# A decoder layer on one core: VectorE's order, one normalisation moved to ScalarE, and evenly cut causal chunks

## Chip, cores, metric

One core of a Trainium2 chip runs the whole layer as one program. The metric is device time in microseconds, the median of several executions; one more execution is taken with the hardware profiler.

## What is computed

Four batches of 2048 rows of 512, everything in float32: causal self-attention with ALiBi, cross-attention with 16 heads to 154 context rows, and a mixture of eight small experts, each with a residual and a normalisation. Cut to what matters here:

```python
scores = einsum('bqe,bke->bqk', x @ W_qk, x) * SCALE + (kpos - qpos) * slope   # causal
x = layernorm(x + softmax(scores) @ (x @ W_v.T))
x = layernorm(x + xattn(ctx, ctx, x, mask))              # x2: softmax over 154 keys, 16 heads
V = x @ Wv.T + bv
s = ln(V @ Wg.T + bg) + sigmoid(alpha) * ln(norms(V @ Wp.T))   # 8 gates per row
w = softmax(top2(s))
delta = sum_e w_e * (silu(V @ W1[e].T + b1[e]) @ W2[e].T + b2[e])
x = layernorm(x + V + delta)
```

## The kernel before

Products are made exact enough by splitting each factor in a high and a low part and adding three matmuls (`product`, lines 55 to 57). ScalarE writes the high part out of PSUM, VectorE the low part; only then is the PSUM bank free.

**Self-attention** (`attention_part`) goes over 16 query tiles of 128 rows per batch. Query tile `i` has `(i + 1) * 128` keys, cut in chunks of 512 with one PSUM bank each; `NCH[i]` is their number. For each chunk TensorE makes 4 x 3 matmuls, and VectorE adds the bias and takes the chunk's maximum in one instruction (L605).

**The rest** (`post_part`) goes over 16 groups of 4 tiles. Four stages work on different groups in one pass: Q (queries and the first scores, group `q`), A (cross-attention, `a`), M (output product, x2, gate, `m`) and F (mixture, `f`). A table, `SCHEDULE`, gives the order in which every engine walks its steps; each engine takes from it those steps in which it has work. Thirteen passes are a hardware loop; a pass has eight rows, one for each of the eight sets of eight heads' scores. The last two groups (M and F, then F alone) follow orders of their own (`LAST`).

Steps that matter here:

- `scores.n`: TensorE, then on VectorE eight masked maxima (L1228) and the shift (L1231); `exps.n.0/1` are ScalarE's eight exponentials (L1152); `norm.n` is VectorE's reciprocal (L1237) and GpSimd's product with it (L958); `pT.n.0/1/2` are TensorE's transposes (L1062, L1066) and ScalarE's copies out.
- `x1T.t`, `x2T.t`, `hT.t`: four or three transposes (L1018), ScalarE's high part (L1126), VectorE's low part (L1209). All transposes take turns in two PSUM banks, so each waits for the one before the last to be copied out.
- `wo.t`, then `wa.t`: the output product, on VectorE the residual (L1250), statistics (L1252, L1255), on GpSimd `spread_a`, `rstd_a` (L980, L983). `x2.t` is VectorE's normalisation (L1219).
- `gate.t`, `ga.t`: gate product and bias. `tanh` (ScalarE, L1183) and `moments` (VectorE, L1276 to L1284; GpSimd, L987) close a group's gate. In the next pass `ranks` (VectorE, L1291 to L1308) gives `s_rel` and the ranks, `gate_exp` (ScalarE, L1187) the exponentials, and `weigh` (VectorE, L1316 to L1328) the two weights and the weighted hidden rows `post_hid`, which hT.0 turns.
- `oT.c`: the attention's output, high part on ScalarE (L1157), low part on VectorE (L1242).
- `xq.c`, `qe.c`: queries of the next group and ScalarE's copy of them (L1166).

All product banks (xq, pv, wo, gate, yv) take turns in two more PSUM banks.

Of the kernel before, what the change touches and what calls it, by code (L numbers as in the profile page):

```python
# [113 lines left out]

# [1344 lines left out]
```

## Time and profile before

| | |
|---|---|
| median of 3 runs | 2869.9 us (2864.54 to 2870.21) |
| the profiled execution | 2868.87 us, span 2867.4 us |
| busy: TensorE, VectorE, ScalarE, GpSimd | 91%, 48%, 40%, 25% of the span |
| one pass of the loop of `post_part` | 92.2 us, 13 passes |
| HBM traffic | 46 GB/s over the span |

A busy share is an average over stages: self-attention ends near 1300 us, the loop runs from about 1500 to 2700. What a change is worth is read from the stretch in which it acts, and there from which wait ends last. A row of a timeline gives start, duration, engine, line and operation; the bracket is the idle time of that engine before it and what ended it. "issue" there is time in which the engine waited for nothing that the profile shows.

### The profile page before, as it was taken

The numbers are of one execution on the slowest core, as the hardware profiler recorded it, in microseconds if no ns is written. First come the engines' busy times: TensorE is split into PE (matmuls) and PEld (weight loads), VectorE is DVE, ScalarE is ACT, GpSimd is POOL, SyncE is SP. The second block draws the span as 40 slices with busy tenths as digits, with TensorE's granted clock in tenths as the row PEclk, the third lists the DMA queues.
The fourth block names the chain that finished last, engine by engine and source line by source line (L and its number), as shares of the span: only waits on it lengthen the run. The fifth ranks groups of instructions, "written<-read, shape, count | busy, mean of one in ns | idle before, by whom it ended". The sixth has DMA issues, their size and how long they took to land.

```text
span 2867.4 us, 45174 instructions
## 1 busy us (share of the span) xinstructions
PE 2599.6 (91%) x14248; PEld 2036.1 (71%) x14248; DVE 1377.7 (48%) x4767; ACT 1149.9 (40%) x3427; POOL 720.3 (25%) x948
## 2 busy tenths in 40 slices
PE   8999999999999999995788889988998889988886
PEld 4878887887888887884466667666676667666665
DVE  1433344333433343333356565565656565566653
ACT  1322222222322232123665556555655556555541
POOL 2110011100110011001233344433443344433432
PEclk9999999999999999997799999999999999999998
DMA  3310011101110020022111111101111111101100
GB/s 135 107 41 27 23 60 57 32 26 49 56 40 26 30 78 31 25 78 69 28 43 44 32 54 50 42 30 50 57 43 41 35 54 50 42 30 49 43 23 30
DMA packets 59859, 133.41 MB, mean 47 GB/s; under 512 B 7587, under 2 KB 10788, under 8 KB 59685
## 3 DMA queue, kind: packets, MB, share of 16 engines
q1 hardware_dynamic: 43172, 77.01, 8.7%
q0 software_dynamic: 16512, 54.38, 5.4%
q8 instruction: 72, 1.18, 0.2%
q14 instruction: 103, 0.84, 0.1%
HBM read 93.78 MB, written 37.59 MB: 46 GB/s over the span
## 4 chain that ended last, share of the span: by engine, by line
PE 23%; DVE 14%; ACT 10%; issue 6%; POOL 0%; DMA 0%; DVEq 0%; SPq 0%; ACTq 0%; POOLq 0%
ACT post_probs L1152 7%; PE p_mmp L55 5%; PE p_mmp L56 5%; PE p_mmp L57 5%; DVE post_probs L1228 3%; PE p_trp L1018 3%; PE p_scores L1051 2%; PE p_trp L1062 1%; ACT post_oT_hi L1157 1%; DVE post_oT_lo L1242 1%; DVE post_stats L1252 1%; DVE post_x L1250 1%; PE p_trp L1066 1%; DVE post_weight L1319 1%; DVE post_hT_lo L1209 1%
## 5 line engine op out<-in xcount | busy, mean ns | idle before, releaser
L1152 ACT ACTIVATE post_probs<-post_probs,post_shift 128x154 f32<-128x154 f32 x1024 | 419.1, 411 | 185.8 <-DVE post_shift L1231 173.7
L958 POOL TENSOR_TENSOR post_probs<-post_probs,post_inv_sum 128x1024 f32<-128x1024 f32 x128 | 242.9, 1898 | 506.9 <-DVE post_inv_sum L1237 506.1
L530 ACT ACTIVATE attn_pT_hi<-a_trp 128x512 fp32r<-128x512 f32 (+3 forms) x160 | 85.1, 532 | 554.9 <-PE a_trp L457 554.9
L1228 DVE CUSTOM_DVE_ANT_0 post_probs<-p_scores,post_mask_row 128x154 f32<-128x154 f32 x1024 | 255.7, 313 | 96.2 <-PE p_scores L1051 73.3
L55 PE MATMUL scores<-attn_xT_hi,attn_qT_lo 128*128 128x512 f32 (+3 forms) x640 | 230.9, 361 | 7.3 <-issue 4.8
L57 PE MATMUL scores<-attn_xT_hi,attn_qT_hi 128*128 128x512 f32 (+3 forms) x640 | 232.2, 363 | 0.0
L56 PE MATMUL scores<-attn_xT_lo,attn_qT_hi 128*128 128x512 f32 (+3 forms) x640 | 231.7, 362 | 0.0
L55 PE MATMUL a_mmp<-attn_v_hi,attn_pT_lo 128*128 128x512 f32 x544 | 222.6, 409 | 1.8 <-DVE attn_pT_lo L597 1.8
L57 PE MATMUL a_mmp<-attn_v_hi,attn_pT_hi 128*128 128x512 f32 x544 | 213.3, 392 | 0.0
L56 PE MATMUL a_mmp<-attn_v_lo,attn_pT_hi 128*128 128x512 f32 x544 | 212.2, 390 | 0.0
L605 DVE CUSTOM_DVE_ANT_0 attn_probs<-scores,attn_alibi 128x512 f32<-128x512 f32 (+3 forms) x160 | 97.8, 612 | 228.7 <-PE scores L57 223.0
L1152 ACT ACTIVATION_READ_ACCUMULATOR post_probs<-post_probs,post_shift 128x1 f32 x1024 | 191.3, 187 | 0.0
L1062 PEld LDWEIGHTS p_trp<-ident,post_probs 128*128 128x128 f32 x1024 | 119.9, 142 | 68.9 <-issue 38.6
L1018 PE MATMUL p_trp<-ident,post_x 128*128 128x128 f32 x512 | 99.4, 327 | 66.9 <-ACT post_pT L1142 41.6
L1062 PE MATMUL p_trp<-ident,post_probs 128*128 128x128 f32 x1024 | 137.9, 276 | 23.1 <-DVE post_x1T_lo L1209 17.9
L597 DVE TENSOR_TENSOR attn_pT_lo<-a_trp,attn_pT_hi 128x512 fp32r<-128x512 f32 (+3 forms) x160 | 97.1, 607 | 128.6 <-ACT attn_pT_hi L530 127.3
L380 POOL DMA_DIRECT2D x<-attn_res x64 | 37.5, 586 | 473.0 <-DVE attn_res L627 454.0
L55 PEld LDWEIGHTS scores<-attn_xT_hi,attn_qT_lo 128*128 128x128 f32 x640 | 120.6, 188 | 27.6 <-issue 8.3
L1142 ACT ACTIVATE post_pT<-p_trp 128x512 f32<-128x512 f32 x256 | 135.6, 580 | 3.1 <-PE p_trp L1062 3.1
L1018 PEld LDWEIGHTS p_trp<-ident,post_x 128*128 128x128 f32 x512 | 65.7, 163 | 98.9 <-issue 42.6
L56 PEld LDWEIGHTS scores<-attn_xT_lo,attn_qT_hi 128*128 128x128 f32 x640 | 120.7, 189 | 19.2
L57 PEld LDWEIGHTS scores<-attn_xT_hi,attn_qT_hi 128*128 128x128 f32 x640 | 120.9, 189 | 17.4
(221 smaller groups left out, 6219.6 us busy)
## 6 DMA issues: line engine op xcount, KB each, us to landing
attn_x_in<-xT_tiles_in SPq DMA_DIRECT2D x64, 256.0 KB, 2.7
attn_res<-x_rows_in POOLq DMA_DIRECT2D x64, 256.0 KB, 2.9
x<-attn_res POOLq DMA_DIRECT2D x64, 256.0 KB, 2.4
post_x<-x SPq DMA_DIRECT2D x16, 1024.0 KB, 5.3
post_x_res<-x SPq DMA_DIRECT2D x64, 256.0 KB, 2.6
result<-post_y POOLq DMA_DIRECT2D x64, 256.0 KB, 2.4
post_kT<-ctx_kT SPq DMA_DIRECT2D x16, 308.0 KB, 3.5
post_vm<-ctx_vm SPq DMA_DIRECT2D x16, 256.0 KB, 2.7
```

The lines of the kernel that those rows point to most:

```text
L55: pe.matmul(out, ll, rh, start=start, stop=False, skip_group_check=skip)
L56: pe.matmul(out, lh, rl, start=False, stop=False, skip_group_check=skip)
L57: return pe.matmul(out, lh, rh, start=False, stop=stop, skip_group_check=skip)
L530: act.activation(pT[m % 2][0][:, 0:w], trp[bank_of("tr", kind, key)][:, 0:w], ACT.Copy) \
L597: dve.tensor_tensor(pT_lo[:, 0:w], trp[k][:, 0:w], pT_hi[:, 0:w].bitcast(F32), ALU.subtract).then_inc(tr_free[k], 1)
L605: dve.tensor_tensor_reduce(probs[i % 2][:, k * 512:k * 512 + w], scores[k][:, 0:w], bias[:, at:at + w], 1.0, CUT, ALU.add, ALU.max, chunk_ ...
L958: pool.tensor_tensor(main, main, inverse.broadcast_to([P, HALF, P]), ALU.mult) \
L1018: last = pe.transpose(out[:, c * P:(c + 1) * P], src[:, c * P:(c + 1) * P], ident[:])
L1062: last = pe.transpose(out[:, r * P:(r + 1) * P], probs[at % 2][:, 4 * k + r, 0:P], ident[:])
L1142: act.activation(pT[:, 0:4, t * P:(t + 1) * P], trp[k][:].rearrange("p (r n) -> p r n", r=4), ACT.Copy).then_inc(tr_free[k], 1)
L1152: act.activation(head, head, ACT.Exp, bias=shift[:, at % 2, j:j + 1], scale=float(DH) ** -0.5, accum_out=row_sum[:, at % 2, j:j + 1]).then ...
L1228: dve.tensor_tensor_reduce(probs[n % 2][:, j, :], scores[:, j % 4, at:at + CTX], mask_row[:], 1.0, CUT, ALU.add, ALU.max, row_max[:, j:j + ...
```

## The change

- **Chunks.** `scored(i, k)` gives start and width of a chunk. Where the last chunk would be 128 wide (query tiles 4, 8 and 12) the last two are now 384 and 256, not 512 and 128.
- **Order.** ranks, gate_exp and weigh stand further ahead in the pass; x2, wa.2 and wa.3 further back; in the last row gate.3 changes places with xq.2, and tanh and moments stand ahead of oT.3. The first product of weigh, `(tanh + 1) * h`, is a step of its own, `silu`, in the pass before.
- **x2.** The normalisation is ScalarE's: `x2 * rstd + offset`. GpSimd works out the offset, with two more operations for each tile. No table load is added.

```diff
+    def scored(i, k):
+        last, single = NCH[i] - 1, i % 4 == 0 and i > 0
+        start = 512 * k - (P if single and k == last else 0)
+        end = min(512 * (k + 1) - (P if single and k == last - 1 else 0), (i + 1) * P)
+        return start, end - start
...
     SCHEDULE = """
-        pT.0.0 pT.0.1 xq.3 norm.1 qe.3 pT.0.2 scores.2 x1T.0 wo.0 exps.2.0 wa.0 wo.1 exps.2.1 wa.1 x2.0 ranks gate_exp split.0
+        pT.0.0 pT.0.1 xq.3 norm.1 qe.3 ranks pT.0.2 scores.2 x1T.0 wo.0 gate_exp exps.2.0 wa.0 wo.1 exps.2.1 wa.1 split.0
...
+                        pool.tensor_tensor(minus_mean[:, t:t + 1], mo_a[:, t, 0:1], minus_one[:], ALU.mult) \
+                            .then_inc(minus_mean_ready, 1)
+                        pool.wait_ge(rstd_a_ready, m * T + t + 1)
+                        pool.wait_ge(minus_mean_ready, m * T + t + 1)
+                        pool.tensor_tensor(offset_a[:, t:t + 1], minus_mean[:, t:t + 1], rstd_a[:, t:t + 1], ALU.mult) \
+                            .then_inc(offset_a_ready, 1)
...
+                    elif what == "x2":
+                        act.wait_ge(offset_a_ready, m * T + at + 1)
+                        act.activation(x2[:, at, :], x2[:, at, :], ACT.Identity, bias=offset_a[:, at:at + 1],
+                                       scale=rstd_a[:, at:at + 1]).then_inc(x2_ready, 1)
...
-                def finish_x2(t):
-                    dve.wait_ge(rstd_a_ready, m * T + t + 1)
-                    layernorm(x2[:, t, :], mo_a[:, t, 0:1], rstd_a[:, t:t + 1]).then_inc(x2_ready, 1)
...
+                def activate_hidden():
+                    dve.wait_ge(tanh_ready, m + 1)
+                    h = hid[:, :, 0:E * INNER]
+                    dve.scalar_tensor_tensor(h, h, 1.0, gate[:, :, E + E * PV:GW], ALU.add, ALU.mult).then_inc(silu_ready, 1)
...
-                    dve.wait_ge(tanh_ready, f + 1)
+                    dve.wait_ge(silu_ready, f + 1)
...
-                    chain_f.link(dve.scalar_tensor_tensor(h, h, 1.0, gate[:, :, E + E * PV:GW],
-                                                          ALU.add, ALU.mult), f)
```

How VectorE's instructions stand at the start of the loop body, before (`post_x` is x2 here, `post_both` the first of the ranks, `post_rank` with `post_s_exp` the first of weigh):

```order
L1237 RECIPROCAL post_inv_sum<-post_row_sum 128x8
...
L1228 ISA post_probs,post_row_max<-p_scores,post_mask_row 128x154
...
L1209 TENSOR_TENSOR post_x1T_lo<-p_trp,post_x1T_hi 128x4x128
...
L1250 TENSOR_TENSOR post_x<-p_mmp,post_x_res 128x512
...
L1219 TENSOR_SCALAR post_x<-post_x,post_mo_a,post_rstd_a 128x512
L1291 TENSOR_TENSOR post_both<-post_both,post_rstd_g 128x64
...
L1308 TENSOR_REDUCE post_rank<-post_beats 128x32
...
L1242 TENSOR_TENSOR post_oT_lo<-p_mmp,post_oT_hi 128x512
...
L1316 SCALAR_TENSOR_TENSOR post_rank<-post_rank,post_s_exp 128x32
```

and after the change:

```order
L1261 RECIPROCAL post_inv_sum<-post_row_sum 128x8
...
L1311 TENSOR_TENSOR post_both<-post_both,post_rstd_g 128x64
...
L1328 TENSOR_REDUCE post_rank<-post_beats 128x32
...
L1252 ISA post_probs,post_row_max<-p_scores,post_mask_row 128x154
...
L1233 TENSOR_TENSOR post_x1T_lo<-p_trp,post_x1T_hi 128x4x128
...
L1342 SCALAR_TENSOR_TENSOR post_rank<-post_rank,post_s_exp 128x32
...
L1352 TENSOR_TENSOR post_hid<-post_hid,post_half_w 128x4x256
L861 REGISTER_ALU
L1233 TENSOR_TENSOR post_x1T_lo<-p_trp,post_x1T_hi 128x4x128
...
L1266 TENSOR_TENSOR post_oT_lo<-p_mmp,post_oT_hi 128x512
```

The ranks have moved ahead of the maxima of scores.2, and weigh ahead of x1T.1's low part, scores.3 and oT.0; the four rows of x2 are gone.

VectorE at the end of the loop body, before:

```order
L1242 TENSOR_TENSOR post_oT_lo<-p_mmp,post_oT_hi 128x512
L853 REGISTER_ALU
L1276 COPY post_both<-post_gate 128x4x8
...
L1284 TENSOR_SCALAR post_spread_g<-post_spread_g 128x8
L860 REGISTER_ALU
L860 COMPARE_AND_BRANCH
```

and after:

```order
L1296 COPY post_both<-post_gate 128x4x8
...
L1304 TENSOR_SCALAR post_spread_g<-post_spread_g 128x8
L1334 SCALAR_TENSOR_TENSOR post_hid<-post_hid,post_gate 128x4x256
...
L1266 TENSOR_TENSOR post_oT_lo<-p_mmp,post_oT_hi 128x512
L866 REGISTER_ALU
L873 REGISTER_ALU
L873 COMPARE_AND_BRANCH
```

moments and the new silu (L1334) have moved ahead of the low part of oT.3, which is now the last of the body.

## Rows read from the trace of the kernel before

**Rows 1.** Busy time by stretch: start:end, length, PE, PEld, DVE, ACT, POOL, clock, DMA

```profile
400.00:700.00 300.00, 294.49 (x1442) 246.14 (x1441) 113.35 (x258) 72.13 (x129) 29.62 (x63) 1.00 0.12 39
...
1617.00:2700.00 1083.00, 968.24 (x6051) 728.96 (x6050) 653.87 (x2699) 610.67 (x2099) 427.23 (x482) 0.94 0.14 44
...
1894.78:1986.96 92.18, 83.39 (x514) 62.84 (x513) 55.77 (x230) 51.86 (x178) 36.12 (x42) 0.93 0.13 45
```

**Rows 2.** Waits of the whole span: who waited for whom, us, times, longest

```profile
PE p_trp L1018 <- DVE post_hid L1328: 88.5, 16, 11.9
```

**Rows 3.** TensorE in order of time, rows 1 to 3 of one pass

```profile
2060.76 0.66 PE L1062 MATMUL p_trp<-ident,post_probs 128*128 128x128 f32 x4 [1.46 <-DVE post_x1T_lo L1209]
...
2066.67 0.66 PE L1018 MATMUL p_trp<-ident,post_x 128*128 128x128 f32 x4 [2.25 <-ACT post_pT L1142]
...
2068.92 0.66 PE L1018 MATMUL p_trp<-ident,post_x 128*128 128x128 f32 x4 [0.59 <-DVE post_x1T_lo L1209]
...
2083.96 0.90 PE L1018 MATMUL p_trp<-ident,post_hid 128*128 128x128 f32 x3 [5.83 <-DVE post_hid L1328]
...
2096.72 0.49 PE L1018 MATMUL p_trp<-ident,post_hid 128*128 128x128 f32 x3
```

**Rows 4.** Busy time by stretch, columns as in rows 1, in two passes

```profile
1976.00:1977.00 1.00, 1.00 (x16) 0.72 (x12) 1.00 (x2) 0.24 (x1) 1.00 (x1) 0.50 0.00 0
...
2088.00:2090.00 2.00, 2.00 (x6) 1.55 (x5) 1.87 (x12) 0.31 (x1) 0.00 (x0) 0.50 0.00 0
2090.00:2092.00 2.00, 2.00 (x10) 1.62 (x9) 0.00 (x0) 1.28 (x4) 0.00 (x0) 1.00 0.00 0
```

**Rows 5.** VectorE in order of time, from oT.3 to silu of the same pass

```profile
2049.93 0.69 DVE L1242 TENSOR_TENSOR post_oT_lo<-p_mmp,post_oT_hi 128x512 fp32r<-128x512 f32 x1 [2.97 <-ACT post_oT_hi L1157]
...
2055.83 0.20 DVE L1237 RECIPROCAL post_inv_sum<-post_row_sum 128x8 f32<-128x8 f32 x1 [3.23 <-issue]
...
2058.36 0.32 DVE L1228 CUSTOM_DVE_ANT_0 post_probs<-p_scores,post_mask_row 128x154 f32<-128x154 f32 x1 [1.69 <-issue]
...
2060.01 0.69 DVE L1209 TENSOR_TENSOR post_x1T_lo<-p_trp,post_x1T_hi 128x512 fp32r<-128x512 f32 x1
...
2064.45 0.22 DVE L1291 TENSOR_TENSOR post_both<-post_both,post_rstd_g 128x64 f32<-128x64 f32 x1
...
2068.07 0.20 DVE L1237 RECIPROCAL post_inv_sum<-post_row_sum 128x8 f32<-128x8 f32 x1
...
2078.14 0.14 DVE L1316 SCALAR_TENSOR_TENSOR post_rank<-post_rank,post_s_exp 128x32 f32<-128x32 f32 x1
...
2081.42 1.22 DVE L1326 SCALAR_TENSOR_TENSOR post_hid<-post_hid,post_gate 128x1024 f32<-128x1024 f32 x1
```

**Rows 6.** ScalarE in order of time, same pass: first exponential of scores.2, and gate_exp

```profile
2060.11 0.42 ACT L1152 ACTIVATE post_probs<-post_probs,post_shift 128x154 f32<-128x154 f32 x1 [6.34 <-DVE post_shift L1231]
...
2065.90 0.23 ACT L1187 ACTIVATE post_s_exp<-post_s_rel 128x32 f32<-128x32 f32 x1 [2.42 <-DVE post_s_rel L1299]
```

**Rows 7.** Groups by shape, self-attention's scores on TensorE: busy us, mean ns

```profile
L56 PE MATMUL scores<-attn_xT_lo,attn_qT_hi 128*128 128x512 f32 x448 | 174.3, 389 | 0.0
...
L56 PE MATMUL scores<-attn_xT_lo,attn_qT_hi 128*128 128x384 f32 x64 | 21.5, 336 | 0.0
...
L56 PE MATMUL scores<-attn_xT_lo,attn_qT_hi 128*128 128x256 f32 x64 | 18.1, 283 | 0.0
...
L56 PE MATMUL scores<-attn_xT_lo,attn_qT_hi 128*128 128x128 f32 x64 | 17.8, 279 | 0.0
```

**Rows 8.** Groups by shape, nearest to the new operations: VectorE, ScalarE, GpSimd

```profile
L1219 DVE TENSOR_SCALAR post_x<-post_x,post_mo_a,post_rstd_a 128x512 f32<-128x512 f32 x64 | 33.9, 529 | 2.4 <-DVE post_oT_lo L1242 2.4
...
L1166 ACT ACTIVATE post_qT<-p_mmp 128x512 f32<-128x512 f32 x64 | 38.0, 594 | 74.9 <-PE p_mmp L57 74.9
...
L536 ACT ACTIVATE attn_probs<-attn_probs,attn_neg_max 128x512 f32<-128x512 f32 x4 | 2.9, 726 | 1.0 <-DVE attn_neg_max L610 1.0
...
L983 POOL TENSOR_TENSOR post_rstd_a<-post_spread_a,post_minus_half 128x1 f32<-128x1 f32 x64 | 35.5, 555 | 5.0
```

**Rows 9.** TensorE in order of time, hT.0 of the last group

```profile
2840.12 1.54 PE L1018 MATMUL p_trp<-ident,post_hid 128*128 128x128 f32 x6 [11.91 <-DVE post_hid L1328]
```

More of the change, by code:

```diff
@@ L446, in body @@
                         pe.wait_ge(s_free, b * ROWS + (FROM_ONE + earlier))
-                        w = min(512, (i + 1) * P - k * 512)
+                        start, w = scored(i, k)
                         for c in range(C):
                             last = product(pe, scores[k][:, 0:w], [t[:, c, :] for t in qT],
-                                           [t[:, c, k * 512:k * 512 + w] for t in xT], c == 0, c == C - 1)
+                                           [t[:, c, start:start + w] for t in xT], c == 0, c == C - 1)
                         last.then_inc(s_full, 1)
@@ L657, in post_part @@
     SCHEDULE = """
-        pT.0.0 pT.0.1 xq.3 norm.1 qe.3 pT.0.2 scores.2 x1T.0 wo.0 exps.2.0 wa.0 wo.1 exps.2.1 wa.1 x2.0 ranks gate_exp split.0
-        pT.1.0 pT.1.1 wo.2 norm.2 x1T.1 wa.2 pT.1.2 scores.3 x1T.2 x2.1 wo.3 exps.3.0 wa.3 pv.0 x2.2 exps.3.1 oT.0 x2.3
-        pT.2.0 pT.2.1 yv.0 norm.3 weigh hT.0 pT.2.2 scores.4 x1T.3 yw.0 ye.0 xq.0 exps.4.0 qe.0 exps.4.1 split.1
+        pT.0.0 pT.0.1 xq.3 norm.1 qe.3 ranks pT.0.2 scores.2 x1T.0 wo.0 gate_exp exps.2.0 wa.0 wo.1 exps.2.1 wa.1 split.0
+        pT.1.0 pT.1.1 wo.2 norm.2 weigh x1T.1 pT.1.2 x2.0 scores.3 x1T.2 wa.2 wo.3 x2.1 exps.3.0 pv.0 wa.3 exps.3.1 oT.0
+        pT.2.0 pT.2.1 yv.0 norm.3 hT.0 pT.2.2 x2.2 scores.4 x1T.3 yw.0 ye.0 xq.0 x2.3 exps.4.0 qe.0 exps.4.1 split.1
         pT.3.0 pT.3.1 yv.1 norm.4 ys.0 hT.1 pT.3.2 scores.5 x2T.0 yw.1 ye.1 y.0 pv.1 exps.5.0 exps.5.1 oT.1
@@ L664, in post_part @@
         pT.6.0 pT.6.1 gate.1 norm.7 ys.3 x2T.3 ga.1 pT.6.2 scores.0 xq.1 qe.1 y.3 gate.2 exps.0.0 ga.2 exps.0.1 split.3
-        pT.7.0 pT.7.1 xq.2 norm.0 qe.2 pT.7.2 scores.1 gate.3 exps.1.0 ga.3 pv.3 exps.1.1 oT.3 moments tanh
+        pT.7.0 pT.7.1 gate.3 norm.0 ga.3 pT.7.2 scores.1 tanh xq.2 moments exps.1.0 silu qe.2 pv.3 exps.1.1 oT.3
     """
@@ L669, in post_part @@
         "MF": """
-            wo.0 wa.0 wo.1 wa.1 ranks gate_exp x2.0 wo.2 wa.2 x2.1 wo.3 wa.3 x2.2 weigh x2.3 yv.0 hT.0 yw.0 ye.0 x2T.0 yv.1 ys.0
+            wo.0 wa.0 wo.1 ranks wa.1 gate_exp x2.0 wo.2 wa.2 x2.1 wo.3 wa.3 x2.2 weigh x2.3 yv.0 hT.0 yw.0 ye.0 x2T.0 yv.1 ys.0
             hT.1 yw.1 ye.1 y.0 gate.0 ga.0 x2T.1 ys.1 yv.2 hT.2 yw.2 ye.2 y.1 gate.1 ga.1 x2T.2 ys.2 yv.3 hT.3 yw.3 ye.3 y.2
-            gate.2 ga.2 x2T.3 ys.3 y.3 gate.3 ga.3 moments tanh
+            gate.2 ga.2 x2T.3 ys.3 y.3 gate.3 ga.3 moments tanh silu
         """,
@@ L773, in post_part @@
         rstd_a = sb("rstd_a", [P, T])
+        minus_mean = sb("minus_mean", [P, T])
+        offset_a = sb("offset_a", [P, T])
+        minus_one = sb("minus_one", [P, 1])
         mo_y = sb("mo_y", [P, 2, 2])
@@ L825, in post_part @@
         rstd_a_ready = sem("rstd_a_ready")
+        minus_mean_ready = sem("minus_mean_ready")
+        offset_a_ready = sem("offset_a_ready")
         x2_ready = sem("x2_ready")
@@ L831, in post_part @@
         tanh_ready = sem("tanh_ready")
+        silu_ready = sem("silu_ready")
         s_rel_ready = sem("s_rel_ready")
@@ L1357, in body @@
                         add_attention(at)
-                    elif what == "x2":
-                        finish_x2(at)
                     elif what == "x2T":
@@ L1367, in body @@
                         gate_ranks()
+                    elif what == "silu":
+                        activate_hidden()
                     elif what == "weigh":
```

18 lines of the change are left out of this document (10 added, 8 removed), and 2 rows, old and new, of the table STAGE.

## The prediction

> **What bounds the kernel now.** I read the stretches first [rows 1]. In the self-attention part TensorE is busy 294.5 of 300 us, so a matmul saved there is time saved. In the loop of the second part it is busy 968 of 1083 us; one pass takes 92.2 us and leaves TensorE idle for about 9. VectorE (55.8 us a pass) and ScalarE (51.9 us) are far from full, so it is single waits that count. The list of waits gives the largest on TensorE: the transposes of the hidden rows (hT.0) wait for `post_hid` 16 times, 88.5 us in all [rows 2]. The order of time on TensorE around row 0 to row 2 of one pass [rows 3] shows four waits: 1.46 us (pT.1.1, for the low half of x1T.0), 2.25 us (x1T.1, for ScalarE's copy of pT.1.0), 0.59 us (x1T.2) and 5.83 us (hT.0). The wait has a tail: after it the granted clock stays at 0.50, the lower of its two levels, until 2090 [rows 4]; some 6 us at half speed are about 3 us of work lost.
>
> Why hidden rows are late is read on VectorE [rows 5]. It leaves the loop body at 2055.83 - 3.23 = 2052.60, stands 3.23 us with nothing to wait for that the profile shows ("issue"), takes norm.1 and two of the eight maxima of scores.2, stands 1.69 us again, and then works almost without a break until 2083.96: x1T.0, wa.0, wa.1, x2.0, the ranks (2064.45 to 2068.07, 3.62 us), norm.2, x1T.1, wa.2, scores.3 and so on, and weigh last of all, from 2078.14. ScalarE in turn waits 2.42 us for the ranks in gate_exp [rows 6], and pT.1.0 is queued behind that: this is TensorE's 2.25 us.
>
> **The change part by part.**
>
> Even chunks. In 3 of 16 query tiles, for 4 batches, the last two chunks become 384 and 256 wide in place of 512 and 128. A 128-wide matmul takes 279 ns, hardly less than the 283 of a 256-wide one; 512 and 384 take 389 and 336 [rows 7]. So each of the 3 x 4 x 12 = 144 pairs saves 389 + 279 - 336 - 283 = 49 ns: 7 us. VectorE's two maxima handle as many columns as before, beside TensorE.
>
> End of the loop body. moments and silu now stand ahead of the split of oT.3. VectorE stood idle 2.97 us there [rows 5]; moments (from the end of oT.3, 2050.6, to 2052.60, some 1.9 us with its gaps) and silu (1.22 us, the row of 2081.42) fill that. gate.3 is moved ahead of xq.2 on TensorE, which gives them their data sooner, and tanh goes ahead of exps.1 on ScalarE, where it waited for nobody. So oT.3 is split at the same time, and VectorE leaves the body 1.85 us sooner, at 2050.75. Nobody waits for the later xq.2 but scores.4, two rows on.
>
> Start of the body. Both gaps stay: norm.1 at 2053.98. From there to the split of x1T.0 it was 4.18 us (2060.01 - 2055.83), now with 3.62 us of ranks in between: 2061.8, which is 1.8 us later than before. pT.1.1's wait grows from 1.46 to 3.2 us. The exponentials of scores.2 start as much later, at 2061.9, and end 3.4 us on, at 2065.2. But gate_exp has its ranks long before, so pT.1.0 is copied at 2065.2 and not at 2066.04 [rows 6]. TensorE came to x1T.1 at 2066.67 - 2.25 = 2064.42, 3.66 us after pT.1.1; now at 2062.6 + 3.66 = 2066.2, with the bank free: x1T.1 no longer waits and is 0.5 us sooner.
>
> Weigh, now ahead of x1T.1's split. On VectorE x1T.0, wa.0, wa.1 and x2.0 took 4.44 us (2060.01 to 2064.45); without x2.0's 0.5 they end at 2061.8 + 3.9 = 2065.7. Then norm.2, 0.1, and weigh without silu: 3.28 us (2078.14 to 2081.42) and 1.22 for the product, as long as silu. That ends at 2070.4, 13.5 us before it did. But the low half of x1T.1 is queued behind it and is done at 2071.1, and TensorE's x1T.2 needs that bank: scores.3 ended at 2068.92 - 0.59 = 2068.33, 1.66 us after x1T.1 began, so now at 2067.9, and x1T.2 waits 3.3 us where it waited 0.59. This is the new wait of the change. x1T.2 starts 2.3 us later than before (2068.92). From there TensorE needs 2083.96 - 5.83 - 2068.92 = 9.2 us to hT.0, which then starts at 2080.4 with its rows ready: **3.55 us sooner** than 2083.96. yv.0 needs the bank of wo.3, which VectorE empties after scores.3 (4.18 - 1.69 - 0.2 = 2.3), x1T.2 (0.6) and wa.2 (half of what is left of the 3.9, 1.65), 0.7 into wa.3: 2071.1 + 5.25 = 2076.4; TensorE comes there at about 2077.4, so this holds by 1 us.
>
> The clock. hT.0 to hT.1 took 12.76 us [rows 3] with some 6 at the lower level. Without that, 3 us are to be had; but between hT.0 and xq.0 VectorE has the split of hT.0, eight maxima and the split of x1T.3 in series, some 3.1 us behind a ScalarE copy, which will show as a wait of about 0.9. I count 2.1. Against that, the two waits of 3.2 and 3.3 us may bring the lower level into row 1. In another pass it came there after shorter ones: 0.50 at 1976 [rows 4], behind a wait of the same 2.25 us. Where it falls on wo.2 to scores.3 it only eats the wait at x1T.2; where it begins later it costs up to 3. Bounds 0 and 3; I take 1.0, nearer to the first, since the first of the two waits stands ahead of that work.
>
> The Trainium skill speaks against this change here: "TensorE: Matmul & The Clock Gate", section "HAM oscillation — how this bites in real kernels", has idle gaps between bursts clock the array down anew each time, and the penalty paid each time. By it, every pass would pay the lower level once in full, the 3 us in place of my 1.0. That is the first rival.
>
> x2 on ScalarE. VectorE loses 4 x 0.53 us a pass [rows 8] (counted above: x2.0 and x2.1 no longer stand before weigh). ScalarE gains four passes over 512 columns with two pointers. Nearest rows: a copy of that width, 0.59, and an exponential with a pointer and a sum, 0.73 [rows 8]; I take 0.73, 2.9 us a pass beside a ScalarE that is 56% busy. x2.0 and x2.1 lie in its wait for scores.3; x2.3 puts off exps.4 by 0.7, which the copies of pT.3 make up before hT.1. GpSimd gets two one-column operations more per tile, in series behind `rstd_a` (0.56 us, the nearest row, taken as the price of each): x2.1 is ready about 1.5 us after wa.1, near 2067.2, and ScalarE asks for it near 2072. Cost nothing; if GpSimd came over 4 us late, exps.3, queued behind x2.1, would wait for it.
>
> Sum. One pass: -3.55 - 2.1 + 1.0 = -4.65 us. The 13 passes of the loop and the group after it, which has the same wait: 14 x 4.65 = 65. In the group after that silu and three x2 leave the chain before hT.0 (1.22 + 3 x 0.53 = 2.8), and in the last one silu (1.2 of a wait of 11.91 us [rows 9], as its place is now beside GpSimd's power). With the 7 of the chunks: 65 + 4 + 7 = 76. The profiled execution took 2868.9 us (span 2867.4, and 1.5 around it), 1.0 under the median of 2869.9; so **2793 us**.
>
> **The rivals.**
> *The lower clock every pass, in full.* It begins after the wait at x1T.2, so that wo.3, pv.0 and yv.0 run at half speed. For it: both waits are longer than the 2.25 us that brought it before. Against it: slow matmuls in row 1 would use up that very wait. 14 x (4.65 - 2.0) = 37, + 11 = 48: 2821 us.
>
> *More than forecast.* VectorE's second gap moves out of the way, and the lower level costs nothing. The rows show the gap a few instructions behind the branch, and none in the rest of the body [rows 5]. The Trainium skill ("Runtime: NRT & Kernel Launch", "Instruction fetch mechanics") has engines fetch their instructions in blocks, in sequence, with a stall behind a taken branch; by it the second gap sits at a block's end, so a program of other length has it elsewhere. Worth 1.69 + 1.0 a pass: 14 x 7.3 = 103, + 11: 2755 us.
>
> *Slower.* The rows after the branch are now short operations, the ranks with a register instruction between each two, in place of the eight long maxima. If VectorE gets its instructions too slowly there, each further gap of 1.69 us delays all that follows. Four gaps eat the 4.65 us of a pass and the 0.8 that the rest is worth per pass; with five, the loop loses 14 x (5 x 1.69 - 4.65) = 53, less 11: 2911 us. Against it: behind the second gap six maxima, two instructions each, took 1.65 us (2058.36 to 2060.01) with no further gap.
>
> *The wait only moves.* wa.2 and wa.3 stand behind weigh now; if VectorE empties wo.3's bank 5.7 us later than I have it, yv.0 waits for what hT.0 waited for. Then only the chunks and the tail are left: 2858 us, which is still faster by 0.4%.
>
> **How the numbers follow.** Forecast 0.50, lower clock in full 0.18, more than forecast 0.18, wait moved 0.07, slower 0.04; 0.03 is left for no change, as where two of the last mix. Predicted is the likeliest, 2793. The range takes in the second rival nearly to its end and the first with its price: 2757 to 2828, which leaves out the slower case, the moved wait and a part of the best. A difference of over 0.2% (6 us) is what a measurement can tell: faster 0.93, same 0.03, slower 0.04.
>
> **What would show it.** hT.0's wait for `post_hid` should be gone from the list of waits, gate_exp's wait for `s_rel` too; x1T.2 should wait about 3.3 us for VectorE's low half of x1T.1, pT.1.1 about 3; weigh should end before scores.3. A pass should take 87.5 us. Scores in self-attention should show 384- and 256-wide pairs and some 7 us less. I am wrong if hT.0 still waits, if yv.0 waits for wa.3, if ScalarE waits for `offset_a`, or if the granted clock after x1T.2 is 0.50 in every pass.

## The result and the profile after

The changed kernel takes **2829.9 us** (median of 4 runs, 2827.3 to 2832.5), the kernel before 2869.9 on the same chip: ratio 0.9865, 95% interval 0.9848 to 0.9882. It is 40 us faster; 77 were forecast, and 2829.9 lies just outside the range (2757 to 2828). The profiled execution took 2832.5 us (span 2831.0), 36.4 less than that of before.

Waits of TensorE over the whole span (who waited for whom, us, times, longest):

```profile
PE p_trp L1082 <- DVE post_x1T_lo L1233: 59.0, 14, 5.5
...
PE p_trp L1038 <- DVE post_x1T_lo L1233: 29.0, 15, 3.8
PE p_mmp L55 <- DVE post_x1T_lo L1233: 16.8, 16, 2.5
...
PE p_trp L1038 <- DVE post_hid L1352: 14.1, 2, 11.6
```

The wait of [rows 2] is gone from the loop: 88.5 us in 16 waits are 14.1 in 2. In its place stand waits for the low halves of x1T: pT.1.1 (59.0 us), x1T.2 (29.0) and xq.0 (16.8). TensorE in order of time, the pass that answers to [rows 3]:

```profile
2048.34 1.11 PE L1082 MATMUL p_trp<-ident,post_probs 128*128 128x128 f32 x4 [4.21 <-DVE post_x1T_lo L1233]
2054.04 0.60 PE L1038 MATMUL p_trp<-ident,post_x 128*128 128x128 f32 x4
...
2057.18 0.66 PE L1038 MATMUL p_trp<-ident,post_x 128*128 128x128 f32 x4 [1.58 <-DVE post_x1T_lo L1233]
...
2066.23 0.49 PE L1038 MATMUL p_trp<-ident,post_hid 128*128 128x128 f32 x3
...
2070.84 0.50 PE L55 MATMUL p_mmp<-post_x1T_hi,post_wq_lo 128*128 128x512 f32 x1 [0.78 <-DVE post_x1T_lo L1233]
...
2077.42 0.49 PE L1038 MATMUL p_trp<-ident,post_hid 128*128 128x128 f32 x3
```

pT.1.1 waits 4.21 us where 3.2 were forecast, x1T.1 does not wait, x1T.2 waits 1.58, hT.0 not at all; hT.0 to hT.1 takes 11.19 us, 12.76 in [rows 3]. VectorE in the same pass, as in [rows 5]:

```profile
2035.51 0.69 DVE L1266 TENSOR_TENSOR post_oT_lo<-p_mmp,post_oT_hi 128x512 fp32r<-128x512 f32 x1 [1.76 <-ACT post_oT_hi L1177]
2039.34 0.20 DVE L1261 RECIPROCAL post_inv_sum<-post_row_sum 128x8 f32<-128x8 f32 x1 [3.14 <-issue]
...
2039.70 1.90 DVE L1313 TENSOR_TENSOR post_both<-post_both,post_gains 128x64 f32<-128x64 f32 x1
...
2047.59 0.69 DVE L1233 TENSOR_TENSOR post_x1T_lo<-p_trp,post_x1T_hi 128x512 fp32r<-128x512 f32 x1
...
2053.19 1.80 DVE L1350 COPY post_hid<-post_hid 128x32 f32<-128x32 f32 x1
2055.02 1.50 DVE L1352 TENSOR_TENSOR post_hid<-post_hid,post_half_w 128x1024 f32<-128x1024 f32 x1
2056.45 0.68 DVE L1233 TENSOR_TENSOR post_x1T_lo<-p_trp,post_x1T_hi 128x512 fp32r<-128x512 f32 x1
```

The order is the intended one: VectorE leaves the body right behind oT.3. But an operation on 64 columns takes 1.90 us, and a copy of 32 columns 1.80. GpSimd at these moments:

```profile
2039.62 1.90 POOL L972 TENSOR_TENSOR post_probs<-post_probs,post_inv_sum 128x1024 f32<-128x1024 f32 x1 [4.38 <-DVE post_inv_sum L1261]
...
2053.05 1.90 POOL L972 TENSOR_TENSOR post_probs<-post_probs,post_inv_sum 128x1024 f32<-128x1024 f32 x1
```

Both long operations end within 0.1 us of the end of GpSimd's normalisation pass (2041.52 and 2054.95), and L1352 runs beside its second product, L974. Below, an operation that lasts until GpSimd's pass ends is called held.

A pass is one closed chain, which can be cut where rows start. Means in us over the twelve passes between the first and the last hT.0 of the loop; the forecast column is worked out from the instants that the prediction gives:

| stretch | before | forecast | after |
|---|---|---|---|
| hT.0 to the split of oT.3 | 57.85 | 55.75 | 57.47 |
| from there until VectorE leaves the body | 2.67 | 0.82 | 0.69 |
| first issue gap | 3.20 | 3.20 | 3.54 |
| first row of the body to x1T.0's low half | 4.06 | 7.8 | 8.25 |
| to x1T.1's low half | 8.33 | 8.6 | 8.85 |
| to x1T.2 on TensorE | 0.95 | 0.8 | 0.73 |
| to hT.0 | 14.97 | 10.2 | 9.42 |
| pass | 92.02 | 87.2 | 88.97 |

### The profile page after: what moved, and what is told of

It is laid out like the page before. It is cut to its first block, busy times and chain, and to the rows that moved or that the text cites. A ratio compares the mean times of both kernels' runs of the same rounds, so it can differ in the third digit from the quotient of the medians.

```text
span 2831.0 us, 45378 instructions
## 1 busy us (share of the span) xinstructions
PE 2578.0 (91%) x14248; PEld 2027.5 (72%) x14248; DVE 1385.1 (49%) x4703; ACT 1200.0 (42%) x3491; POOL 749.7 (26%) x1077
## 4 chain that ended last, share of the span: by engine, by line
PE 22%; DVE 15%; ACT 10%; issue 6%; POOL 1%; DMA 0%; DVEq 0%; SPq 0%; ACTq 0%; POOLq 0%
ACT post_probs L1172 7%; PE p_mmp L55 5%; PE p_mmp L56 5%; PE p_mmp L57 5%; DVE post_probs L1252 4%; PE p_trp L1038 2%; PE p_trp L1082 2%; PE p_scores L1071 1%; DVE post_oT_lo L1266 1%; DVE post_x1T_lo L1233 1%; DVE post_both L1313 1%; DVE post_square L1286 1%; ACT post_oT_hi L1177 1%; DVE post_hT_lo L1233 1%; DVE post_stats L1359 1%
## 5 line engine op out<-in xcount | busy, mean ns | idle before, releaser
L1038 PE MATMUL p_trp<-ident,post_x 128*128 128x128 f32 x512 | 86.2, 294 | 64.2 <-DVE post_x1T_lo L1233 29.0
L382 POOL TENSOR_TENSOR attn_spread<-attn_moments,attn_eps 128x1 f32<-128x1 f32 x64 | 11.9, 187 | 468.2 <-DVE attn_moments L629 468.2
```

Of the source, the lines that this page charges most:

```text
L1038: last = pe.transpose(out[:, c * P:(c + 1) * P], src[:, c * P:(c + 1) * P], ident[:])
```

## The experiments

Each kernel was timed in rounds beside the kernel before. Times of different chips are compared by their ratios to it; the change itself has 0.9865.

### The two parts that are not order

The even chunks alone, on the kernel before (`scored` and its two uses, no other line of the diff):

> The kernel before with the even chunks alone. By the trace of the changed kernel, where self-attention's last wait for pv stood 2.4 us earlier than before: 2867.5 us, 2.4 less than 2869.9 (ratio 0.9992). By the prediction's term (144 pairs of 49 ns): 2863 us (0.9975). If self-attention ends earlier but the time does not follow, the start of the second part hides it: 2870.

Measured 2865.7 us, ratio 0.9971 (0.9960 to 0.9982): 8.3 us less, near the prediction's 7. In the profile of after, self-attention ends only 2.4 us sooner, because the granted clock falls where a batch begins, and not equally in each execution. The rows show 380 to 400 us in before, in after, and in the run with other last rows in two groups (below); columns as in [rows 1]:

```profile
380.00:400.00 20.00, 17.71 (x80) 14.42 (x79) 5.97 (x13) 3.71 (x8) 2.42 (x5) 0.91 0.23 70
```
```profile
380.00:400.00 20.00, 17.42 (x72) 14.35 (x71) 5.60 (x13) 3.83 (x8) 2.43 (x5) 0.83 0.22 69
```
```profile
380.00:400.00 20.00, 17.34 (x88) 14.36 (x87) 5.96 (x13) 4.25 (x9) 2.42 (x5) 1.00 0.21 70
```

From the first to the last transpose of query rows (L446) self-attention takes 1173.2, 1171.9 and 1168.2 us in these three profiles, at a mean granted clock of 0.996, 0.991 and 0.996; the last two have the same chunks. Of the 15 profiles with even chunks, seven take 1168.2 to 1168.9 us at 0.996, seven 1171.9 to 1173.0 at 0.991, and one 1175.1 at 0.990.

x2 back on VectorE, in the changed kernel:

```diff
-                    elif what == "x2":
-                        act.wait_ge(offset_a_ready, m * T + at + 1)
-                        act.activation(x2[:, at, :], x2[:, at, :], ACT.Identity, bias=offset_a[:, at:at + 1],
+                def finish_x2(t):
+                    dve.wait_ge(rstd_a_ready, m * T + t + 1)
+                    layernorm(x2[:, t, :], mo_a[:, t, 0:1], rstd_a[:, t:t + 1]).then_inc(x2_ready, 1)
```

> The changed kernel with the normalisation x2 back on VectorE, at the same places of the order, and GpSimd's two extra operations gone. By the prediction x2 on ScalarE cost nothing, and VectorE gains only what stands ahead of x1T.2: x2.0 is now behind x1T.1 and ahead of scores.3, so x1T.2's wait grows by its 0.53 us: 14 x 0.5 = 7 us more, 2837. The rival, that four passes of 0.8 us on ScalarE are what held the change back: faster than 2829.9, by up to 14 x 1 us, 2816.

Measured 2826.1 us, 0.9838 (0.9824 to 0.9851): not slower, against the first expectation, and at most some 8 us faster, an amount that the two intervals do not settle. A pass takes 88.79 us against 88.97. So x2's engine accounts for at most 8 of the 37 us that are missing.

```profile
L1180 ACT ACTIVATE post_x<-post_x,post_offset_a,post_rstd_a 128x512 f32<-128x512 f32 x64 | 51.9, 813 | 9.6 <-POOL post_offset_a L1003 7.2 <-ACT post_y L1196 2.4
```

In the profile of after (groups of instructions: busy us, mean ns, idle before) the new operation takes 0.81 us where 0.73 was taken, and waits 9.6 us in 64 times. GpSimd's two take 0.20 us each where 0.56 was.

### GpSimd's pass beside ranks and weigh

Two exchanges of neighbours in the changed kernel, first one at a time:

```diff
-        pT.0.0 pT.0.1 xq.3 norm.1 qe.3 ranks pT.0.2
+        pT.0.0 pT.0.1 xq.3 ranks norm.1 qe.3 pT.0.2
```

> The changed kernel with the ranks ahead of norm.1, so that GpSimd's normalisation of the probabilities (1.90 us) no longer runs beside them. Theory 1, small VectorE operations are held while that runs: the rank operation at L1313 takes 0.23 us in place of 1.90, the low half of x1T.0 is 1.7 us sooner, pT.1.1's wait falls from 4.2-5.5 to 2.5-3.8 us, a pass is 1.7 us shorter or more (less time at the lower clock behind it): 2829.9 - 14 x 1.7 = 2806 or less. Theory 2, the stall belongs to the instructions behind the loop's branch: a gap or a long operation of 1.7 us stays among the first VectorE rows of the pass, and the time stays at 2830.

```diff
-        pT.1.0 pT.1.1 wo.2 norm.2 weigh x1T.1
+        pT.1.0 pT.1.1 wo.2 weigh norm.2 x1T.1
```

> The changed kernel with weigh ahead of norm.2, so that GpSimd's pass starts only behind weigh. Theory 1: the copy at L1350 takes 0.18 us in place of 1.80 and the product 1.22 in place of 1.50, so the low half of x1T.1 is 1.9 us sooner and x1T.2's wait (1.2 to 2.7 us) goes, 1.6 us a pass: 2829.9 - 14 x 1.6 = 2807. The rival, that x1T.2 waits for something else that is late as well (scores.3 or ScalarE's copies), and a later norm.2 delays pT.2.0: no change, 2830, with a new wait at pT.2.0.

The ranks alone: 2823.2 us, 0.9818 (0.9804 to 0.9832), short of theory 1's 2806. Weigh alone: **2797.7 us, 0.9732** (0.9719 to 0.9745). VectorE with the ranks moved, and with weigh moved:

```profile
2037.02 0.23 DVE L1313 TENSOR_TENSOR post_both<-post_both,post_gains 128x64 f32<-128x64 f32 x1
...
2039.00 0.19 DVE L1319 TENSOR_TENSOR post_s_rel<-post_s,post_s_max 128x32 f32<-128x32 f32 x1 [1.05 <-issue]
```
```profile
2040.08 0.18 DVE L1350 COPY post_hid<-post_hid 128x32 f32<-128x32 f32 x1
2040.30 1.22 DVE L1352 TENSOR_TENSOR post_hid<-post_hid,post_half_w 128x1024 f32<-128x1024 f32 x1
```

Out of GpSimd's way the three operations take 0.23, 0.18 and 1.22 us in place of 1.90, 1.80 and 1.50: theory 1. For the ranks theory 2 is right as well: a second gap of 1.05 us stays in them, with no GpSimd work beside it, and so x1T.0 comes 0.8 us sooner and not 1.7. Most of that is given back in this profile (pass 88.75): from x1T.2 to hT.0 eight passes of twelve take 10.6 us at the lower clock, where in after it was three. Weigh shortens the stretch to x1T.1 from 8.85 to 7.34 us and a pass to 86.93.

The same exchange in the kernel before:

```diff
-        pT.2.0 pT.2.1 yv.0 norm.3 weigh hT.0
+        pT.2.0 pT.2.1 yv.0 weigh norm.3 hT.0
```

> The kernel before with weigh ahead of norm.3, so that GpSimd's pass starts behind it. If the hold is a property of the two engines and not of the change: the operation at L1319 takes 0.2 us in place of 1.50, weigh is 1.3 to 1.6 us shorter, hT.0's wait falls from 5.2 to 3.8 us, and 14 groups give 14 x 1.4 = 20 us: 2850 (ratio 0.993). If norm.3, now 4.5 us later, makes pT.3.0 wait: less, down to no change.

In before, in the pass of [rows 5], VectorE and GpSimd:

```profile
2078.75 1.50 DVE L1319 TENSOR_TENSOR post_weight<-post_rank,post_den 128x32 f32<-128x32 f32 x1
```
```profile
2078.30 1.90 POOL L958 TENSOR_TENSOR post_probs<-post_probs,post_inv_sum 128x1024 f32<-128x1024 f32 x1 [1.65 <-DVE post_inv_sum L1237]
```

and VectorE in this run:

```profile
2073.57 0.19 DVE L1319 TENSOR_TENSOR post_weight<-post_rank,post_den 128x32 f32<-128x32 f32 x1
```

2843.1 us, 0.9904 (0.9886 to 0.9923), 27 us less. So the hold was in the kernel before too: the 3.28 us that the prediction took for weigh from [rows 5] contain 1.3 of it. One exchange there gives two thirds of what the whole change gave.

To tell the second gap from a hold, norm.1 behind the maxima of scores.2, in the kernel before:

```diff
-        pT.0.0 pT.0.1 xq.3 norm.1 qe.3 pT.0.2 scores.2 x1T.0
+        pT.0.0 pT.0.1 xq.3 qe.3 pT.0.2 scores.2 norm.1 x1T.0
```

> The kernel before with norm.1 behind the maxima of scores.2, so that GpSimd's pass starts behind them. If VectorE's second gap of 1.69 us among the maxima is a hold by that pass: it goes, x1T.0's low half is 1.7 us sooner, pT.1.1's wait of 1.3 us goes, and the pass is up to 1.7 us shorter: 2846 to 2870. If it belongs to the instructions behind the branch, as the gap of 1.05 us in the ranks with no GpSimd work beside it suggests: a gap of 1 to 2 us stays among the maxima, and the time is 2870.

VectorE, then TensorE:

```profile
2064.57 0.32 DVE L1228 CUSTOM_DVE_ANT_0 post_probs<-p_scores,post_mask_row 128x154 f32<-128x154 f32 x1 [1.39 <-issue]
```
```profile
2068.79 1.50 PE L1062 MATMUL p_trp<-ident,post_probs 128*128 128x128 f32 x6 [3.57 <-POOL post_probs_end L960]
```

The gap stays, 1.39 us, with no GpSimd pass beside it: it belongs to what stands behind the branch. The time was missed: 2882.4 us, 1.0044 (1.0029 to 1.0059), since pT.1.0 now waits 3.57 us for the later GpSimd pass, which the expectation left out.

Both exchanges together (the two diffs above):

> The changed kernel with the ranks ahead of norm.1 and weigh ahead of norm.2. If both holds by GpSimd's pass are separate and VectorE's chain sets x1T.2: the low half of x1T.0 is 0.9 us sooner than with weigh alone moved (7.36 us behind the first row of the pass in place of 8.25), x1T.2 as much: 14 x 0.9 = 13 us less than 2797.7, 2785. If the time at the lower clock behind pT.1.1 eats it, as it did when the ranks alone were moved (6.6 us of 13): between 2785 and 2797, and the span from pT.1.1 to x1T.2 stays 0.5 us longer.

2785.6 us, 0.9705 (0.9692 to 0.9718); x1T.0's low half comes 7.45 us behind the first row, and a pass takes 85.96.

Two other places, each with the other step where the last run had it. Weigh behind oT.0:

```diff
-        pT.1.0 pT.1.1 wo.2 weigh norm.2 x1T.1
+        pT.1.0 pT.1.1 wo.2 norm.2 x1T.1
...
-        exps.3.1 oT.0
+        exps.3.1 oT.0 weigh
```

> The changed kernel with the ranks ahead of norm.1 and weigh behind oT.0, so that it stands ahead of none of x1T.1, scores.3, x1T.2, wa.2 and wa.3. By VectorE's rows x1T.2 then waits 0.6 us or less, and weigh ends 24 us behind the first row of the pass where TensorE comes to hT.0 at 23: hT.0 waits about 1 us, and a pass is about as long as with weigh ahead of norm.2 (87 us): 2785 to 2797. If moving weigh away from x1T.1 alone were enough and hid did not come late: 86 us a pass, 2784. If hT.0 waits 3 us or more as in the kernel before: 2815 or more.

The ranks behind x1T.0:

```diff
-        xq.3 ranks norm.1 qe.3 pT.0.2 scores.2 x1T.0 wo.0 gate_exp exps.2.0 wa.0
+        xq.3 norm.1 qe.3 pT.0.2 scores.2 x1T.0 ranks wo.0 exps.2.0 gate_exp wa.0
```

> The kernel with both moved ahead of GpSimd's passes, but the ranks behind the low half of x1T.0. This asks what the lower clock behind pT.1.1 costs. pT.1.1's wait falls from 3.4 to about 1.3 us, the granted clock of wo.2 stays at 1.00 in place of 0.50, and x1T.1 starts 4 us sooner; but VectorE has the same work up to the low half of x1T.1, so x1T.2 waits for it, about 4 us, and the lower clock comes behind that wait, on wo.3 and pv.0, where nothing hides it: 1 to 2 us a pass more, 2800 to 2815 against 2785.6. If VectorE's chain alone decides and the clock does not: 2785 again.

Weigh behind oT.0: 2795.6 us, 0.9745 (0.9731 to 0.9759); hT.0 waits 0.94 to 0.96 us and a pass takes 87.10, as expected. The ranks behind x1T.0: 2787.7 us, 0.9709 (0.9692 to 0.9726), no difference. The path was another than expected: pT.1.1 no longer waits, but wo.2 does, for the bank that wa.0 empties behind the ranks.

```profile
2028.31 0.79 PE L55 MATMUL p_mmp<-post_wo_hi,post_oT_lo 128*128 128x512 f32 x1 [3.51 <-DVE post_x L1274]
```

VectorE's chain to x1T.1 is as long either way (3.51 + 11.15 us against 7.45 + 7.15), and the wait comes at another place of it. The clock fell behind that wait as it did behind the other, so this run says nothing on what the clock costs.

### The last row of the table

xq.2 ahead of scores.1 again, gate.3 behind it, moments, tanh and silu still ahead of oT.3:

```diff
-        pT.7.0 pT.7.1 gate.3 norm.0 ga.3 pT.7.2 scores.1 tanh xq.2 moments exps.1.0 silu qe.2 pv.3 exps.1.1 oT.3
+        pT.7.0 pT.7.1 xq.2 norm.0 qe.2 pT.7.2 scores.1 gate.3 exps.1.0 ga.3 moments tanh silu pv.3 exps.1.1 oT.3
```

> The changed kernel with the last row of the table as before but for its end: xq.2 ahead of scores.1 and gate.3 behind it again, moments, tanh and silu still ahead of oT.3. Theory: gate.3 in xq.2's place costs 0.57 us at pT.7.2 in every pass and 4.5 us in the second fill pass, which has no gate.3 to put there; 13 x 0.57 + 4.5 = 12 us less, 2818. The rival: moments and silu now come 3 us later and hold up oT.3 on VectorE, which then leaves the body later by as much, and pT.1.1 waits longer: 14 x 1 to 3 us more, 2844 to 2872.

2829.8 us, 0.9862 (0.9847 to 0.9877): no difference. The 0.57 us at pT.7.2 go, and oT.3 is split 0.5 us later in the pass (57.95 us behind hT.0): neither theory by itself.

The order of that row in two groups outside the loop. The second fill pass (`QAW`) gets the old row, the group behind the loop (`AMF`) splits oT.3 ahead of moments and silu:

```diff
+    LAST["QAW"] = SCHEDULE.replace(LATE, "pT.7.0 pT.7.1 xq.2 norm.0 qe.2 pT.7.2 scores.1 gate.3 exps.1.0 ga.3 pv.3 exps.1.1 oT.3 moments tanh silu")
+    LAST["AMF"] = SCHEDULE.replace(LATE, "pT.7.0 pT.7.1 gate.3 norm.0 ga.3 pT.7.2 scores.1 tanh xq.2 exps.1.0 qe.2 pv.3 exps.1.1 oT.3 moments silu")
```

> The changed kernel with two groups outside the loop given other last rows: the second fill pass has xq.2 ahead of scores.1 again, and the group behind the loop splits oT.3 ahead of moments and silu. Theory: the fill pass gets its 4.5 us back (the wait of 5.34 us and the slow products behind it) and the first product of the next group waits 1.5 us again in place of 4.24: 7 us less, 2823. If only one of them is on the path: 2825 or 2827.

2815.3 us, 0.9815 (0.9800 to 0.9830): 14.4 us by the ratios, more than expected. The last row of the second fill pass in after, TensorE and then the clock:

```profile
1415.85 0.69 PE L1086 MATMUL p_trp<-ident,post_probs_end 128*128 128x128 f32 x2 [5.34 <-ACT post_pT L1162]
```
```profile
1420.00:1422.00 2.00, 2.00 (x6) 1.52 (x6) 0.26 (x3) 1.67 (x8) 0.00 (x0) 0.50 0.00 0
```

First product of the group after that one (M and F alone), in after and here:

```profile
2736.19 0.70 PE L55 MATMUL p_mmp<-post_wo_hi,post_oT_lo 128*128 128x512 f32 x1 [4.24 <-DVEq L1269]
```
```profile
2719.63 0.50 PE L55 MATMUL p_mmp<-post_wo_hi,post_oT_lo 128*128 128x512 f32 x1 [1.55 <-DVEq L1273]
```

From hT.0 of the group behind the loop to the next hT.0 it is 65.92 us against 70.32, and from the last transpose of query rows to the first hT.0 275.6 against 282.6: 4.4 and 7.0 us in these profiles.

What lies between hT.0 and oT.3 in the loop. ScalarE in after, from the first exponential of scores.1 to oT.3's high part:

```profile
2030.91 0.42 ACT L1172 ACTIVATE post_probs<-post_probs,post_shift 128x154 f32<-128x154 f32 x1 [2.47 <-DVE post_shift L1255]
...
2032.56 0.58 ACT L1190 ACTIVATE post_qT<-p_mmp 128x512 f32<-128x512 f32 x1
2033.25 0.43 ACT L1172 ACTIVATE post_probs<-post_probs,post_shift 128x154 f32<-128x154 f32 x1
...
2034.90 0.58 ACT L1177 ACTIVATE post_oT_hi<-p_mmp 128x512 fp32r<-128x512 f32 x1
```

qe.2 (L1190) stands among the exponentials and puts off oT.3 by 0.70 us. The next two runs move it behind oT.3, alone and with norm.0 behind ga.3:

```diff
-        pT.7.0 pT.7.1 gate.3 norm.0 ga.3 pT.7.2 scores.1 tanh xq.2 moments exps.1.0 silu qe.2 pv.3 exps.1.1 oT.3
+        pT.7.0 pT.7.1 gate.3 norm.0 ga.3 pT.7.2 scores.1 tanh xq.2 moments exps.1.0 silu pv.3 exps.1.1 oT.3 qe.2
```

> The changed kernel with qe.2, ScalarE's copy of xq.2, behind oT.3 in place of between the two halves of exps.1. Theory: from hT.0 to the split of oT.3 a pass gained 0.38 us where 2.1 were forecast, because ScalarE's copy of oT.3 comes 1.19 us later, 0.70 of it by qe.2 ahead of it. Then that stretch falls from 57.5 to 56.8 us: 14 x 0.7 = 10 us, 2820. The rival: oT.3 waits for TensorE's pv.3, which is late itself: 57.5 stays, 2830.

> As the run with qe.2 behind oT.3, and norm.0 behind ga.3, so that GpSimd's pass no longer holds VectorE's square at L1286 (1.63 us in place of 0.22), behind which the maxima of scores.1 stand. Theory: the shift of scores.1 comes 0.48 us sooner, the stretch from hT.0 to oT.3 falls by both, to 56.3 us: 14 x 1.2 = 17 us, 2813. The rival: norm.0 itself comes too late for pT.0.0 then, which waits for GpSimd: no more than with qe.2 alone, or 2830 and over.

qe.2 alone: 2826.6 us, 0.9827 (0.9810 to 0.9844), 11 us by the ratios; the stretch is 56.71 us, 0.76 shorter. With norm.0 moved too: 2823.5 us, 0.9825 (0.9809 to 0.9840), no further gain; the stretch is 56.58, 0.13 shorter and not 0.48. But this run does not say that the hold is cheap, since it only moves it. The square takes 0.22 us, the maxima of scores.1 start 0.65 us sooner, and then the shift is held (VectorE and GpSimd in this run):

```profile
2024.52 0.68 DVE L1255 TENSOR_SCALAR post_shift<-post_row_max 128x8 f32<-128x8 f32 x1
```
```profile
2023.27 1.90 POOL L972 TENSOR_TENSOR post_probs<-post_probs,post_inv_sum 128x1024 f32<-128x1024 f32 x1
```

It takes 0.68 us where it takes 0.17 in after, and ends 0.03 us behind GpSimd's pass.

The profile of qe.2 alone is 6.4 us under that of after, and in its loop most of the gain is given back (pass 88.78): x1T.2 waits longer,

```profile
2050.82 1.02 PE L1038 MATMUL p_trp<-ident,post_x 128*128 128x128 f32 x4 [3.79 <-DVE post_x1T_lo L1233]
```

and in eight passes of twelve the lower clock behind it makes the stretch from x1T.2 to hT.0 10.4 to 10.6 us in place of 9.0. In these eight the clock did not fall behind pT.1.1, which waits 1.7 to 2.5 us here, so TensorE came to x1T.2 sooner.

### All together

Both exchanges and the two groups' own last rows:

```diff
+        pT.0.0 pT.0.1 xq.3 ranks norm.1 qe.3 pT.0.2
+        pT.1.0 pT.1.1 wo.2 weigh norm.2 x1T.1
...
+    LAST["QAW"] = SCHEDULE.replace(LATE, "pT.7.0 pT.7.1 xq.2 norm.0 qe.2 pT.7.2 scores.1 gate.3 exps.1.0 ga.3 pv.3 exps.1.1 oT.3 moments tanh silu")
```

> The ranks ahead of norm.1, weigh ahead of norm.2, and the last row of the second fill pass and of the group behind the loop as in the run of the two kinds. They act in different groups, so the gains should add: 2785.6 less 7 to 14.6 us, 2771 to 2779. If the group behind the loop is already relieved by weigh's place: 2782.

2779.4 us, 0.9686 (0.9667 to 0.9706): 5 us less than the exchanges alone, below what was expected, and the two intervals touch. With qe.2 behind oT.3 as well, and with norm.0 behind ga.3 besides:

> The same without norm.0 behind ga.3: 2779.4 less 8 to 10, 2770, if qe.2's 0.70 us are on the chain; 5 us more than with both.

> All that helped together: ranks ahead of norm.1, weigh ahead of norm.2, the other last rows of the two groups outside the loop, and the last row of the loop with qe.2 behind oT.3 and norm.0 behind ga.3. If the stretches of a pass add up (they are one chain): 2779.4 less 12 to 17, 2765. If a shorter way to oT.3 only lengthens pT.1.1's wait: 2779.

2768.5 us, **0.9628** (0.9612 to 0.9645), and 2770.7 us, 0.9632 (0.9614 to 0.9651). The two are equal, and both beat either kernel: 3.7% under before, where the change alone has 1.35%.

## Why the prediction was wrong

**What was right.** hT.0's wait left the loop, x1T.1 did not wait, the new waits stand at pT.1.1 and x1T.2. From the split of oT.3 to hT.0 a pass gained 34.18 - 31.48 = 2.70 us, 3.09 without the lower clock (below), where 3.55 were forecast: the pass of [rows 3] had 5.83 us of wait at hT.0, the twelve had 4.9 on average. The chunks gave 8.3 us for 7, the last group 0.8 for 1.2. VectorE's first gap stayed, and so did the second, as the run with the ranks first shows: 1.17 us on average of twelve passes, 1.57 before. So the second rival, in which it moves out of the way, falls; in after itself it cannot be seen, since the hold at L1313 covers it. That gate_exp's wait for `s_rel` would go was wrong: it grew from 49.4 to 79.6 us. But it lies where ScalarE has nothing else to do until scores.2 has its shift, and pT.1.0 is no longer held by it.

**The first step that failed: "I count 2.1" behind hT.0.** The stretch from hT.0 to oT.3 gained 0.38 us. The lower clock did go from there, but oT.3 was not "split at the same time". The prediction asked VectorE and TensorE about the last row, and ScalarE only about tanh. Us behind hT.0, means of the twelve passes:

| | before | after | qe.2 last | norm.0 moved too |
|---|---|---|---|---|
| hT.1 | 12.74 | 11.18 | 11.18 | 11.18 |
| scores.1 done on TensorE | 51.52 | 49.77 | 49.73 | 49.73 |
| VectorE's first maximum of scores.1 | 51.74 | 50.64 | 50.60 | 49.95 |
| shift of scores.1 done | 53.94 | 52.84 | 52.80 | 52.66 |
| ScalarE starts oT.3's high part | 57.24 | 56.86 | 56.10 | 55.97 |

Three pieces make up the 1.7 us that are missing.

- To hT.1, 0.54. It comes 1.56 us sooner, not 2.1: without the lower clock TensorE's work up to xq.0 is 2.3 us shorter where 3 were taken, and xq.0 then waits 0.8, near the forecast's 0.9.
- From hT.1 to the shift of scores.1, 0.46. TensorE has these scores 1.75 us sooner, but the square of ga.3 is held (1.63 us for 0.22), so that VectorE starts on them only 1.10 sooner. The run with norm.0 moved shows it: there the maxima start 0.22 us behind the scores, as in before. The held square in after, and GpSimd:

```profile
2026.77 1.63 DVE L1286 TENSOR_TENSOR post_square<-post_gate 128x64 f32<-128x64 f32 x1
```
```profile
2026.42 1.90 POOL L972 TENSOR_TENSOR post_probs<-post_probs,post_inv_sum 128x1024 f32<-128x1024 f32 x1 [0.21 <-DVE post_inv_sum L1261]
```

- From the shift to oT.3, 0.72. oT.3's high part waits in ScalarE's queue behind the exponentials of scores.1. In before the first of these and oT.3's high part stand

```profile
2137.94 0.42 ACT L1152 ACTIVATE post_probs<-post_probs,post_shift 128x154 f32<-128x154 f32 x1 [2.20 <-DVE post_shift L1231]
...
2141.21 0.57 ACT L1157 ACTIVATE post_oT_hi<-p_mmp 128x512 fp32r<-128x512 f32 x1
```

3.27 us apart, in after 2034.90 - 2030.91 = 3.99: qe.2, moved in between and costed at nothing ("Nobody waits for the later xq.2 but scores.4"). Moving it out gave 0.76 us of the stretch back.

This step is 1.7 us a pass, 21 us in twelve.

**The second: fourteen times the loop's gain.** The last row was read in the loop alone. In the second fill pass there is no gate.3 to stand in xq.2's place: TensorE waits 5.34 us for the copy of pT.7.0, whose bank pT.7.2 needs, and then runs xq.2 at the granted clock of 0.50. In the group behind the loop there are no exps.1 to wait for, and oT.3, now behind moments and silu on VectorE, comes 2.7 us late. Up to the first hT.0 behind the fill passes 6 us are missing against the forecast, and 9 from the last hT.0 of the loop to the second behind it; giving the two groups rows of their own brought 14.

**The lower clock** was the first rival, at 2821 the nearest to the time, and yet not the cause of most of the miss. Granted clock behind x1T.2 in two passes of after (columns as in [rows 1]):

```profile
1968.00:1970.00 2.00, 2.00 (x7) 1.54 (x7) 1.97 (x14) 1.76 (x5) 0.00 (x0) 0.58 0.00 0
...
1880.00:1882.00 2.00, 2.00 (x10) 1.63 (x9) 1.97 (x13) 1.91 (x5) 0.00 (x0) 1.00 0.00 0
```

Behind a wait of 2.66 us at x1T.2 (the first) it fell, behind 1.37 us (the second) not. From x1T.2 to hT.0 three passes of twelve take 10.6 us and nine 9.03: 0.39 on average, less than the 1.0 taken. Behind pT.1.1 it falls to 0.50 in every pass, but there it eats x1T.2's wait, as forecast. No run took the lower clock away by itself.

**What was not forecast in either direction.** Weigh beside norm.2 cost 2.0 us a pass in the loop, 4.0 and 1.7 in the two groups behind it (30 us in these profiles, 38 by the ratios). It is hardly a part of the miss, since the price of weigh was read from rows with a hold of nearly the same length (1.3 us at L1319; 1.6 at L1350 in after). That weigh ahead of norm.2 gives 0.9732 x 2869.9 = 2793, the predicted time, is chance.

The sum, profile against profile: 39.6 us short of 76 (3.55 - 1.0 is counted ahead of an hT.0, the 2.1 behind it). Twelve passes 12 x (4.65 - 3.05) = 19; to the first hT.0 6; from the loop's last hT.0 to the second behind it 9; self-attention 4.6, which is the clock of that execution; the rest under 1.

## What to carry to other kernels

When a step is moved, read each engine's queue at its new place, and ask of every short instruction what is queued behind it and who needs that: 0.7 us of a copy that "nobody waits for" was on the loop's chain. A gain read in the steady loop does not hold for the fill and drain groups that share its table. Where a short VectorE operation lasts much longer than its shape, look at GpSimd at that moment before its duration is used as a price: an exchange of two neighbours was worth 27 us before the change and 38 after it. And when GpSimd's pass is moved away from one short operation, look at the one that stands beside it then: in the last row the hold went from the square to the shift.

## What the runs showed of the hardware

VectorE operations with both inputs in SBUF, copies within SBUF, and the shift (one input in SBUF) last until GpSimd's pass over 1024 columns ends: 1.90 us for 0.23 (L1313), 1.80 for 0.18 (L1350), 1.50 for 0.19 (L1319 of before), 0.68 for 0.17 (L1255 with norm.0 moved). Maxima that read PSUM ran on beside the same pass in the run with the ranks first. The Trainium skill ("SBUF — State Buffer", "SBUF: two separate sides") has it so: the port pair that the two engines share is an exclusive lock, taken for a whole instruction by whichever starts first, and a VectorE operation needs it if it has two SBUF inputs or runs in a mode that uses both ports. The traces agree: the four named end 0.03 to 0.08 us behind the pass.

Behind the loop's branch VectorE has two gaps: one of 3.2 to 3.5 us on average, and one that ended 2.53, 2.24 and 2.19 us behind the first row (before, ranks first, norm.1 late), 1.69, 1.05 and 1.39 us long, with other operations around it each time. Whether it keeps to a time or to a place in the program is open. The traces also hold register and semaphore instructions, and counted with these it stands ahead of the ninth instruction behind the branch in all twelve passes of before and of norm.1 late, and ahead of the twelfth in those of the ranks first. That it stands elsewhere in the longer program is what the second rival had; that it costs nothing there did not come true.
